# The scale columns of the next token tile computed one tile ahead, in the quantization of a BitNet-style FFN on eight cores

## The chip, the cores and the metric

The kernel runs on all 8 cores of one Trainium2 chip. Each core computes two of the sixteen sequences and talks to no other core. The metric is the device time of the slowest core, in microseconds (us).

## The reference

One transformer layer in pre-norm form: LayerNorm, attention with LoRA-corrected q and v, a residual; then LayerNorm, a gated feed-forward network whose weights are ternary and whose activations are rounded to 8-bit steps, and a second residual. x is 16 x 2048 x 1024 in f32, the inner width is 4096. The part that the change touches is the activation rounding ahead of the down projection:

```python
def _act_quant(x):
    scale = 127.0 / jnp.clip(jnp.max(jnp.abs(x), axis=-1, keepdims=True), 1e-05)
    xq = jnp.clip(jnp.round(x * scale), -128.0, 127.0) / scale
    return x + jax.lax.stop_gradient(xq - x)

def _bitlinear(x, w):
    return jnp.einsum('bsi,oi->bso', _act_quant(x), _weight_quant(w))

gate = jax.nn.silu(_bitlinear(x, w_gate))
up = _bitlinear(x, w_up)
return _bitlinear(gate * up, w_down)
```

Every token (a row of 4096 inner values) has one scale, worked out from the largest absolute value of its row.

## The kernel before

The program is written as one recording. `p.op(engine, ...)` appends an instruction to an engine's list; nothing reorders the list afterwards, so the order of the calls is the order on each engine. `Prog` keeps one counter per engine: an operation that reads or writes a buffer `B(...)` waits until the counter of the engine that last wrote or read it has come to the value noted there. Each engine works through its own list in order.

The work of a core has these stages. First the three FFN weights are made ternary, transposed and stored in DRAM (lines 343 to 425). Then, for each of the two sequences: LayerNorm and transposes, the q, k and v projections, attention, the output projection, and the FFN. The FFN takes the 2048 tokens in four groups of 512 (`g`), so there are 8 groups in all; a group is four tiles of 128 tokens (`k`, `GT` = 4). In a group:

- TensorE transposes the group's rounded input (line 963), then for each of eight windows of 512 inner columns (`fw`, `FW` = 8) multiplies it with the gate and the up weights (lines 993 and 1000). ScalarE applies SiLU (line 1010), VectorE multiplies gate by up into `h_sb` (line 1014) and takes the largest absolute value of the window into `hmax` (line 1021).
- Then comes the quantization of `h_sb`, lines 1026 to 1073, the loop that the change touches. For each tile `k`, VectorE computes five columns of one number per token in `colb` (lines 1032, 1035, 1037, 1040, 1042): the maximum over the eight windows, its clip at 1e-5, a 127th of it, the reciprocal `sch` of that (the scale), and `kd`, the factor for the later output. Then for each window: ScalarE multiplies by `sch` and adds a large constant that rounds (line 1048), into one of the two slots of `hq_tmp`, by turns; VectorE subtracts the constant into one of the two slots of `hq2` (line 1055); TensorE transposes four blocks of 128 into PSUM (line 1064); VectorE copies these into `hi_fm` (line 1069). That is 32 tiles in all, with 256 windows.
- `ffn_a_sv(g + 1)` prepares the input of the next group on ScalarE and VectorE, and the down projection (line 1090) streams its weights through the two slots of `dstream` (line 1080, issued by SyncE and GpSimd by turns) and multiplies. VectorE adds the result to the residual (line 1104), and GpSimd issues the stores of y (line 1111).

All instructions of a tile stand in VectorE's list ahead of those of the next tile, so a tile's five scale columns stand behind the last copy (line 1069) of the tile before it.

Of the kernel before, what the change touches and what calls it, by code (L numbers as in the profile page):

```python
# [203 lines left out]
def build_program(cfg):  # L204
# [10 lines left out]
    GT = G // 128  # L215
# [28 lines left out]
    p = Prog(nc)  # L244
    bufs = {}

    def B(*key):
        if key not in bufs:
            bufs[key] = Buf(str(key))
        return bufs[key]  # L250
# [42 lines left out]
    colb = sb.alloc("colb", [128, 64], F32)  # L293
# [7 lines left out]
    def pbuf(i):  # L301
        return B("psum", i)
# [3 lines left out]
         reads=[B("cst")], writes=[B("eyebf")])  # L306
# [5 lines left out]
    for nm, dst, src, pd in [("aq", blkaq, BLKAQ, 128), ("av", blkav, BLKAV, 128),  # L312
# [3 lines left out]
              writes=[B("cst")])  # L316
        p.op("vector", (lambda d_, s_: lambda e: e.tensor_copy(d_[:], s_))(dst, stg),
             reads=[B("cst")], writes=[B("blk", nm)])
# [245 lines left out]
    for s in range(BL):  # L564
# [20 lines left out]
        for ti in range(KT):  # L585
            if ti + 1 < KT:
                ln_st[ti + 1] = ln1_a(ti + 1)
            xs, bh = ln_st.pop(ti)
# [5 lines left out]
                reads=bh + [brs, bxt], writes=[bxt])  # L594
# [6 lines left out]
        for fc in range(FCH):  # L601
# [7 lines left out]
                  writes=[bwb])  # L609
            for cc in range(CC):  # L610
                for tw in range(NQW):
# [6 lines left out]
                         reads=[bwb, B("xn1")], writes=[pbuf(tw % 4)])  # L618
            for tw in range(NQW):
# [7 lines left out]
                else:  # L627
# [4 lines left out]
                    if jv == 1 and tw == 0:  # L632
# [5 lines left out]
                     reads=[pbuf(tw % 4), B("bqkv")], writes=[bd] + xdep)  # L638
            if fc >= 2 * CC:
# [40 lines left out]
                for hh in range(2):  # L680
                    h = 2 * j + hh
                    for k0 in range(0, KT, 8):
                        kn = min(8, KT - k0)
                        pi = 6 + (k0 // 8) % 2
                        for ki in range(kn):
# [9 lines left out]
                                 reads=[bv, B("eyebf")], writes=[pbuf(pi)])  # L695
# [5 lines left out]
                             reads=[pbuf(pi)], writes=[B("vtm", h)])  # L701
        p.op("vector", lambda e: e.memset(v_tm[:, :, :, 64:65], 1.0),
             writes=[B("vtm_ones")])
# [45 lines left out]
        def make_evac(j, qw, ob):  # L749
            def _emit():  # L750
# [32 lines left out]
             reads=[], writes=[B("den"), B("vch")])  # L783

        for j in range(CC):
            hA, hB = 2 * j, 2 * j + 1
            for qw in range(NQW):
# [15 lines left out]
                for kt in range(KT):  # L803
# [6 lines left out]
                         reads=[B("k", j), B("q", j, qw)], writes=[pbuf(pa)])  # L810
# [5 lines left out]
                         reads=[B("k", j), B("q", j, qw)], writes=[pbuf(pa + 1)])  # L816
# [4 lines left out]
                         reads=[pbuf(pa), pbuf(pa + 1), B("exps", kt % 3)],  # L821
                         writes=[B("exps", kt % 3)])
# [7 lines left out]
            if j == min(3, CC - 1):  # L830
                p.dma("sync",
                      lambda e: e.dma_start(out=bcsel_sb[0:32, :], in_=BCSEL),
                      writes=[B("bcsel")] +
# [3 lines left out]
             reads=[B("den")], writes=[B("den")])  # L837
        for j in range(CC):
            for qw in range(NQW):
# [9 lines left out]
                     reads=[B("bcsel"), B("den")], writes=[pbuf(bk)])  # L849
# [5 lines left out]
                     reads=[pbuf(bk), B("ofm", j)], writes=[B("ofm", j)])  # L855
        p.fence()
        for c8 in range(CC):
# [5 lines left out]
                  writes=[B("wpb")])  # L863
        for ti in range(KT):
# [5 lines left out]
                  writes=[B("x2h", ti, 0)])  # L870
# [4 lines left out]
                  writes=[B("x2h", ti, 1)])  # L875
# [3 lines left out]
                 reads=[B("bprojb"), B("x2h", ti, 0), B("x2h", ti, 1),  # L879
                        B("x2", ti)],  # L880
                 writes=[B("x2", ti)])
            for half in range(CH):
                ph = (2 * ti + half) % 4
                for cc in range(CC):
# [6 lines left out]
                         reads=[B("ofm", cc), B("wpb")], writes=[pbuf(ph)])  # L891
# [4 lines left out]
                     reads=[pbuf(ph), B("x2", ti)], writes=[B("x2", ti)])  # L896
# [78 lines left out]
        for g in range(NG):  # L975
            ffn_a_tr(g)
            FWB = 1
            for fw in range(FW):
# [3 lines left out]
                if fin == 0:  # L982
                    for sl, scr, qn in ((0, SGT, "sync"), (1, SUT, "gpsimd")):
# [5 lines left out]
                              writes=[B("ts", fp, sl)])  # L989
                for k in range(GT):  # L990
                    for cc in range(CC):
# [6 lines left out]
                             reads=[B("xifm", k), B("ts", fp, 0)], writes=[pbuf(k)])  # L998
# [6 lines left out]
                             reads=[B("xifm", k), B("ts", fp, 1)], writes=[pbuf(4 + k)])  # L1005
                for k in range(GT):
# [5 lines left out]
                         reads=[pbuf(k), B("gus", k), B("silu")], writes=[B("silu")])  # L1012
# [5 lines left out]
                         reads=[pbuf(4 + k), B("gus", k), B("silu")],  # L1018
                         writes=[B("h", k)])
# [3 lines left out]
                             h_sb[:, k_, f_ * FWS:(f_ + 1) * FWS],  # L1023
                             AX.X, ALU.max, apply_absolute_value=True))(k, fw),
                         reads=[B("h", k), B("hmax", k)], writes=[B("hmax", k)])
            for k in range(GT):
                mxh = colb[:, 36 + k:37 + k]
                ivh = colb[:, 40 + k:41 + k]
                sch = colb[:, 44 + k:45 + k]
                kd = colb[:, 48 + k:49 + k]  # L1030
                bh = B("hcols", k)
                p.op("vector", (lambda k_, m_: lambda e: e.tensor_reduce(
                    m_, hmax[:, k_, 0:FW], AX.X, ALU.max))(k, mxh),
                    reads=[B("hmax", k), bh], writes=[bh])
                p.op("vector", (lambda m_: lambda e: e.tensor_scalar_max(
                    m_, m_, 1e-5))(mxh), reads=[bh], writes=[bh])
                p.op("vector", (lambda i_, m_: lambda e: e.tensor_scalar(
                    i_, m_, 1.0 / 127, None, ALU.mult))(ivh, mxh),
                    reads=[bh], writes=[bh])
                p.op("vector", (lambda s_, i_: lambda e: e.reciprocal(s_, i_))(sch, ivh),  # L1040
                     reads=[bh], writes=[bh])
                p.op("vector", (lambda d_, i_: lambda e: e.tensor_scalar(
                    d_, i_, mean_d, None, ALU.mult))(kd, ivh),
                    reads=[bh, B("mean", "d")], writes=[B("kd", k)])
                for fw in range(FW):
                    fpar = fw % 2
                    p.op("scalar",
                         (lambda k_, f_, s_, fp_: lambda e: e.activation(  # L1048
                             hq_tmp[:, fp_, 0:FWS],
                             h_sb[:, k_, f_ * FWS:(f_ + 1) * FWS],  # L1050
                             AF.Identity, scale=s_, bias=magic_col))(k, fw, sch, fpar),
                         reads=[B("h", k), bh, B("magic"), B("hqt", fpar)],
                         writes=[B("hqt", fpar)])
                    p.op("vector",
                         (lambda f_, fp_: lambda e: e.tensor_scalar(  # L1055
                             hq2[:, fp_, 0:FWS], hq_tmp[:, fp_, 0:FWS],
                             MAGIC, None, ALU.subtract))(fw, fpar),
                         reads=[B("hqt", fpar), B("hq2", fpar)],
                         writes=[B("hq2", fpar)])
                    gn = FWS // 128  # L1060
                    pi = 6 + fpar
                    for gi in range(gn):
                        p.op("tensor",
                             (lambda i_, o_: lambda e: e.transpose(o_, i_, eyebf[:]))(  # L1064
                                 hq2[:, fpar, gi * 128:(gi + 1) * 128],
                                 PB[pi][:, gi * 128:(gi + 1) * 128]),
                             reads=[B("hq2", fpar), B("eyebf")], writes=[pbuf(pi)])
                    p.op("vector",
                         (lambda o_, i_, g_: lambda e: e.tensor_copy(o_, i_))(
                             hi_fm[:, fw * 4:fw * 4 + gn, k * 128:(k + 1) * 128],  # L1070
                             PB[pi][:, 0:gn * 128].rearrange("p (a b) -> p a b", a=gn),
                             gn),
                         reads=[pbuf(pi)], writes=[B("hifm")])
            if g + 1 < NG:
                ffn_a_sv(g + 1)
            for fb in range(0, FI, 3):
# [6 lines left out]
                      writes=[B("ds", di)])  # L1083
                for fi in range(nfi):
                    gfi = fb + fi
                    for k in range(GT):
                        for half in range(CH):
# [7 lines left out]
                                 reads=[B("hifm"), B("ds", di)],  # L1095
                                 writes=[pbuf(pk % 8)])
            outs = []
            for k in range(GT):
                ti = g * GT + k
                kd = colb[:, 48 + k:49 + k]  # L1100
                for half in range(CH):
# [5 lines left out]
                         reads=[pbuf(pk % 8), B("kd", k), B("x2", ti)],  # L1107
                         writes=[B("x2", ti)])
# [69 lines left out]
```

How the kernel before makes its waits and increments, by code:

```python
                        def _f(eng):  # L150
                            waited = {}
                            for waits, emitf, inc_sem, inc_val in ops:
                                for sem, val in waits.items():
                                    if waited.get(sem, 0) < val:
                                        eng.wait_ge(sems[sem], val)
                                        waited[sem] = val
                                if emitf is not None:
                                    inst = emitf(eng)
                                    inst.then_inc(
                                        sems[inc_sem],
                                        16 if inc_sem.startswith("d_") else 1)
```

## Time and profile before

| what | value |
|---|---|
| median of the runs | 5454.74 us (two runs: 5458.69 and 5450.78) |
| the profiled execution | 5453.75 us |
| its span, first to last instruction, slowest core (core 6) | 5452.2 us |
| spans of the eight cores | 5410.4 to 5452.2 us |
| PE busy | 3507.9 us, 64% of the span |
| PE weight loads busy | 1373.8 us, 25% |
| ScalarE (ACT) busy | 1923.6 us, 35% |
| VectorE (DVE) busy | 1686.8 us, 31% |
| GpSimd (POOL) busy | 232.1 us, 4% |
| mean granted TensorE clock of core 6 | 0.835 |

The span is one profiled execution on the core that took longest; it lies 1.55 us under that execution's own time. Busy time is a sum over stages whose limits differ, so the shares alone don't say what bounds a stage. In the rows of the trace, "idle before" is the time in which an engine stood still ahead of an instruction, followed by what ended that time. A granted clock of 1.00 is 2.4 GHz and 0.50 is 1.2 GHz.

### The profile page before, as it was taken

The numbers are of one execution on the slowest core, as the hardware profiler recorded it, in microseconds if no ns is written. First come the engines' busy times: TensorE is split into PE (matmuls) and PEld (weight loads), VectorE is DVE, ScalarE is ACT, GpSimd is POOL, SyncE is SP. The second block draws the span as 40 slices with busy tenths as digits, with TensorE's granted clock in tenths as the row PEclk, the third lists the DMA queues.
The fourth block names the chain that finished last, engine by engine and source line by source line (L and its number), as shares of the span: only waits on it lengthen the run. The fifth ranks groups of instructions, "written<-read, shape, count | busy, mean of one in ns | idle before, by whom it ended". The sixth has DMA issues, their size and how long they took to land.

```text
span 5452.2 us, 50161 instructions; the slowest of 8 cores (5410.4 to 5452.2 us)
## 1 busy us (share of the span) xinstructions
PE 3507.9 (64%) x15494; PEld 1373.8 (25%) x15494; DVE 1686.8 (31%) x3187; ACT 1923.6 (35%) x2456; POOL 232.1 (4%) x293
## 2 busy tenths in 40 slices
PE   0111218678888657778686347688887676868685
PEld 0110113212222223333333123212121233333342
DVE  4455520121111244343433210221111354343432
ACT  0211222247777212222322122267777023131311
POOL 0000100000000000000000000000000000000000
PEclk9999999668888678888797678678888587979797
DMA  5556513100000223324242322000000321415141
GB/s 186 186 186 228 161 48 30 12 1 4 8 4 5 40 69 105 114 88 128 74 143 68 96 40 23 7 3 4 8 4 4 77 89 64 155 58 166 54 154 66
DMA packets 232724, 403.44 MB, mean 74 GB/s; under 512 B 78992, under 2 KB 144720, under 8 KB 230352
## 3 DMA queue, kind: packets, MB, share of 16 engines
q0 software_dynamic: 105616, 161.76, 11.5%
q1 hardware_dynamic: 108224, 171.34, 10.1%
q10 hardware_dynamic: 18624, 67.11, 3.9%
q8 instruction: 133, 2.18, 0.2%
q14 instruction: 127, 1.04, 0.1%
HBM read 370.81 MB, written 41.94 MB: 76 GB/s over the span
## 4 chain that ended last, share of the span: by engine, by line
PE 53%; DMA 16%; DVE 14%; ACT 8%; issue 8%; DVEq 1%; ACTq 0%; SPq 0%; POOLq 0%
PE ps_all L794 9%; PE ps_all L1000 8%; PE ps_all L993 8%; PE ps_all L613 6%; PE ps_all L1090 6%; PE ps_all L806 5%; DMA dstream<-s_dT 3%; PE ps_all L1064 3%; ACT exps L818 3%; DMA xstage<-x 2%; PE ps_all L886 2%; DVE hq L1055 2%; PE ps_all L844 2%; DMA wp_st<-w_gate 2%; DMA den_all<-o_tmp 2%
## 5 line engine op out<-in xcount | busy, mean ns | idle before, releaser
L818 ACT ACTIVATE exps<-ps_all 128x1024 bf16<-128x1024 f32 x1024 | 973.8, 1046 | 276.2 <-PE ps_all L812 263.0
L794 PE MATMUL ps_all<-exps,v_tm 128*65 128x512 bf16 x2048 | 725.1, 434 | 218.9 <-DVE o_tmp L763 124.1
L1000 PE MATMUL ps_all<-tstream,xi_fm 128*128 128x512 bf16 x2048 | 785.6, 384 | 58.4 <-DMA tstream<-s_uT 58.4
L993 PE MATMUL ps_all<-tstream,xi_fm 128*128 128x512 bf16 x2048 | 786.8, 384 | 0.0
L1090 PE MATMUL ps_all<-dstream,hi_fm 128*128 128x512 bf16 x2048 | 468.5, 390 | 32.9 <-DMA dstream<-s_dT 25.0
L812 PE MATMUL ps_all<-q_fm,k_fm 64*128 64x512 bf16 x1024 | 417.7, 428 | 0.0
L613 PE MATMUL ps_all<-xn_fm,wst_b 128*128 128x512 bf16 x1536 | 391.7, 408 | 39.8 <-ACT k_fm L635 23.9
L806 PE MATMUL ps_all<-q_fm,k_fm 64*128 64x512 bf16 x1024 | 416.9, 427 | 0.0
L1010 ACT ACTIVATE silu_t<-ps_all,colb 128x512 f32<-128x512 f32 x256 | 176.0, 687 | 676.7 <-PE ps_all L993 676.6
L1064 PE MATMUL ps_all<-eyebf,hq 128*128 128x128 bf16 x1024 | 149.7, 301 | 354.2 <-DVE hq L1055 354.2
L1014 DVE SCALAR_TENSOR_TENSOR h_sb<-ps_all,colb,silu_t 128x512 bf16<-128x512 f32 x256 | 192.2, 751 | 579.8 <-ACT silu_t L1010 465.2
L759 DVE CAST o_fm<-ps_all 64x512 bf16<-64x512 f32 x64 | 43.7, 682 | 998.5 <-PE ps_all L794 998.5
L402 PE MATMUL ps_all<-eyebf,wp_tn 128*128 128x128 bf16 x768 | 99.6, 305 | 333.9 <-DVE wp_tn L392 327.6
L1048 ACT ACTIVATE hq_tmp<-h_sb,wcols,colb 128x512 f32<-128x512 bf16 x256 | 203.8, 811 | 269.9 <-DVE hq L1055 133.8
L794 PEld LDWEIGHTS ps_all<-exps,v_tm 128*65 128x65 bf16 x2048 | 158.3, 116 | 552.4 <-issue 552.4
L1000 PEld LDWEIGHTS ps_all<-tstream,xi_fm 128*128 128x128 bf16 x2048 | 202.4, 99 | 308.5 <-issue 72.5
L1090 PEld LDWEIGHTS ps_all<-dstream,hi_fm 128*128 128x128 bf16 x2048 | 202.5, 100 | 297.0 <-issue 76.6
L993 PEld LDWEIGHTS ps_all<-tstream,xi_fm 128*128 128x128 bf16 x2048 | 202.6, 99 | 245.6 <-issue 10.0
L386 ACT ACTIVATE wp_q<-wp_st,wcols 128x1024 f32<-128x1024 f32 (+1 forms) x72 | 109.7, 1524 | 415.6 <-DVE wp_tn L392 144.7
L613 PEld LDWEIGHTS ps_all<-xn_fm,wst_b 128*128 128x128 bf16 x1536 | 155.7, 104 | 269.8 <-issue 131.3
L545 PE MATMUL ps_all<-eyebf,xn1t 128*128 128x128 bf16 x256 | 32.4, 306 | 294.9 <-ACT xn1t L592 276.8
L670 DVE SCALAR_TENSOR_TENSOR v_ch<-ps_all,v_ch 128x512 bf16<-128x512 f32 x64 | 44.3, 691 | 570.0 <-ACT t_sb L655 452.2
(105 smaller groups left out, 3139.0 us busy)
## 6 DMA issues: line engine op xcount, KB each, us to landing
tstream<-s_gT SPq DMA_DIRECT2D x64, 1024.0 KB, 5.6
tstream<-s_uT POOLq DMA_DIRECT2D x64, 1024.0 KB, 8.2
dstream<-s_dT SPq DMA_DIRECT2D x40, 768.0 KB, 4.6
dstream<-s_dT POOLq DMA_DIRECT2D x40, 768.0 KB, 5.1
wp_st<-w_gate ACTq DMA_DIRECT2D x4, 4096.0 KB, 24.0
wp_st<-w_gate SPq DMA_DIRECT2D x4, 4096.0 KB, 16.7
wp_st<-w_up SPq DMA_DIRECT2D x4, 4096.0 KB, 24.1
wp_st<-w_up ACTq DMA_DIRECT2D x4, 4096.0 KB, 24.5
```

The lines of the kernel that those rows point to most:

```text
L613: (lambda l_, r_, t_, st_, sp_: lambda e: e.matmul(PS[:, t_, 0:QWS], l_, r_, start=st_, stop=sp_))(wb[:, cc, :], xn1_fm[:, cc, tw * QWS:(t ...
L794: (lambda l_, r_, po_, st_, sp_: lambda e: e.matmul(PS[0:65, po_, 0:QWS], l_, r_, start=st_, stop=sp_))(v_tm[:, kt, h, 0:65], exps[:, kt % ...
L806: (lambda l_, r_, pa_: lambda e: e.matmul(PS[:, pa_, 0:QWS], l_, r_, start=True, stop=True))(k_fm[0:64, j, kt * 128:(kt + 1) * 128], q_fm[ ...
L812: (lambda l_, r_, pa_: lambda e: e.matmul(PS[:, pa_ + 1, 0:QWS], l_, r_, start=True, stop=True))(k_fm[64:128, j, kt * 128:(kt + 1) * 128], ...
L818: (lambda d_, s_: lambda e: e.activation(d_, s_, AF.Exp, scale=ASCALE))(exps[:, kt % 3, :, :], PS[:, pa:pa + 2, 0:QWS]),
L993: (lambda l_, r_, k_, st_, sp_: lambda e: e.matmul(PS[:, k_, 0:FWS], l_, r_, start=st_, stop=sp_))(xi_fm[:, cc, k * 128:(k + 1) * 128], ts ...
L1000: (lambda l_, r_, k_, st_, sp_: lambda e: e.matmul(PS[:, 4 + k_, 0:FWS], l_, r_, start=st_, stop=sp_))(xi_fm[:, cc, k * 128:(k + 1) * 128] ...
L1010: (lambda k_, g_: lambda e: e.activation(silu_t[:], PS[:, k_, 0:FWS], AF.Silu, scale=g_))(k, gs),
L1014: (lambda d_, k_, u_: lambda e: e.scalar_tensor_tensor(d_, PS[:, 4 + k_, 0:FWS], u_, silu_t[:], ALU.mult, ALU.mult))(h_sb[:, k, fw * FWS:( ...
L1048: (lambda k_, f_, s_, fp_: lambda e: e.activation(hq_tmp[:, fp_, 0:FWS], h_sb[:, k_, f_ * FWS:(f_ + 1) * FWS], AF.Identity, scale=s_, bias ...
L1064: (lambda i_, o_: lambda e: e.transpose(o_, i_, eyebf[:]))(hq2[:, fpar, gi * 128:(gi + 1) * 128], PB[pi][:, gi * 128:(gi + 1) * 128]),
L1090: (lambda l_, r_, pk_, st_, sp_: lambda e: e.matmul(PS[:, pk_, 0:CHW], l_, r_, start=st_, stop=sp_))(hi_fm[:, gfi, k * 128:(k + 1) * 128], ...
```

## The change

The five scale instructions become a function `hq_scales(k)`. The function is called for tile 0 ahead of the tile loop, and inside the loop for tile `k + 1` ahead of the work on tile `k`. No instruction is added or removed; `kd`, `sch` and the other columns keep a place of their own for each tile. Lines behind the function move down by seven (1048, 1055, 1064, 1069 and 1090 become 1055, 1062, 1071, 1076 and 1097).

```diff
-            for k in range(GT):
+            def hq_scales(k):
                 mxh = colb[:, 36 + k:37 + k]
                 ivh = colb[:, 40 + k:41 + k]
                 sch = colb[:, 44 + k:45 + k]
...
-                p.op("vector", (lambda s_, i_: lambda e: e.reciprocal(s_, i_))(sch, ivh),
-                     reads=[bh], writes=[bh])
+                p.op("vector", (lambda s_, i_: lambda e: e.reciprocal(s_, i_))(
+                    sch, ivh), reads=[bh], writes=[bh])
                 p.op("vector", (lambda d_, i_: lambda e: e.tensor_scalar(
                     d_, i_, mean_d, None, ALU.mult))(kd, ivh),
                     reads=[bh, B("mean", "d")], writes=[B("kd", k)])
+
+            hq_scales(0)
+            for k in range(GT):
+                if k + 1 < GT:
+                    hq_scales(k + 1)
+                sch = colb[:, 44 + k:45 + k]
+                bh = B("hcols", k)
                 for fw in range(FW):
                     fpar = fw % 2
                     p.op("scalar",
```

VectorE's list where a group's quantization begins, before the change: the last maximum of the windows, the scale columns of tile 0, then its first window (`hq_90` is the slot tensor `hq2`).

```order
L1021 TENSOR_REDUCE hmax<-h_sb 128x1
L1032 TENSOR_REDUCE colb<-hmax 128x1
L1035 TENSOR_SCALAR colb<-colb 128x1
L1037 TENSOR_SCALAR colb<-colb 128x1
L1040 RECIPROCAL colb<-colb 128x1
L1042 TENSOR_SCALAR colb<-colb,wcols 128x1
L1055 TENSOR_SCALAR hq_90<-hq_tmp 128x512
L1069 COPY hi_fm<-ps_all 128x4x128
```

The same place with the change: the columns of tile 0 and behind them those of tile 1.

```order
L1032 TENSOR_REDUCE colb<-hmax 128x1
L1035 TENSOR_SCALAR colb<-colb 128x1
L1037 TENSOR_SCALAR colb<-colb 128x1
L1040 RECIPROCAL colb<-colb 128x1
L1042 TENSOR_SCALAR colb<-colb,wcols 128x1
L1032 TENSOR_REDUCE colb<-hmax 128x1
L1035 TENSOR_SCALAR colb<-colb 128x1
L1037 TENSOR_SCALAR colb<-colb 128x1
L1040 RECIPROCAL colb<-colb 128x1
L1042 TENSOR_SCALAR colb<-colb,wcols 128x1
L1062 TENSOR_SCALAR hq_90<-hq_tmp 128x512
L1076 COPY hi_fm<-ps_all 128x4x128
```

Five instructions now stand between the columns of tile 0 and its first subtraction. At the borders from tile 0 to 1 and from tile 1 to 2 the list reads as before, but the five instructions are those of the tile after the next one. The third border, from tile 2 to tile 3, before the change:

```order
L1055 TENSOR_SCALAR hq_90<-hq_tmp 128x512
L1069 COPY hi_fm<-ps_all 128x4x128
L1032 TENSOR_REDUCE colb<-hmax 128x1
L1035 TENSOR_SCALAR colb<-colb 128x1
L1037 TENSOR_SCALAR colb<-colb 128x1
L1040 RECIPROCAL colb<-colb 128x1
L1042 TENSOR_SCALAR colb<-colb,wcols 128x1
L1055 TENSOR_SCALAR hq_90<-hq_tmp 128x512
```

And with the change, the last two windows of tile 2 and the first of tile 3:

```order
L1062 TENSOR_SCALAR hq_90<-hq_tmp 128x512
L1076 COPY hi_fm<-ps_all 128x4x128
L1062 TENSOR_SCALAR hq_90<-hq_tmp 128x512
L1076 COPY hi_fm<-ps_all 128x4x128
L1062 TENSOR_SCALAR hq_90<-hq_tmp 128x512
```

Nothing stands between the tiles there any more. The lists of ScalarE, TensorE and the DMA queues are in the same order as before.

## Rows read from the trace of the kernel before

**Rows 1.** The page, part 4: the chain that ended last, by engine.
```profile
PE 53%; DMA 16%; DVE 14%; ACT 8%; issue 8%; DVEq 1%; ACTq 0%; SPq 0%; POOLq 0%
```

**Rows 2.** Groups by line: busy us, mean ns; idle us before them, and its releasers.
```profile
L1090 PE MATMUL ps_all<-dstream,hi_fm 128*128 128x512 bf16 x2048 | 468.5, 390 | 32.9 <-DMA dstream<-s_dT 25.0 <-DVE colb L495 5.8 <-DVE hi_fm L1069 1.9
...
L1048 ACT ACTIVATE hq_tmp<-h_sb,wcols,colb 128x512 f32<-128x512 bf16 x256 | 203.8, 811 | 269.9 <-DVE hq L1055 133.8 <-DVE colb L1040 130.7 <-DVE colb L1042 5.1
...
L1055 DVE TENSOR_SCALAR hq<-hq_tmp 128x512 bf16<-128x512 f32 x256 | 107.2, 419 | 23.9 <-ACT hq_tmp L1048 23.7
```

**Rows 3.** Busy time in the first and last of the eight quantization stages.
```profile
core 6: us, PE busy (x) PEld busy (x) DVE busy (x) ACT busy (x) POOL busy (x), PEclk, DMA share, GB/s
2142.60:2204.80 62.20, 18.71 (x128) 11.15 (x129) 28.09 (x87) 28.25 (x40) 0.00 (x0) 0.51 0.00 1
...
5321.00:5383.30 62.30, 18.62 (x128) 11.06 (x129) 28.63 (x86) 25.47 (x32) 0.00 (x0) 0.53 0.00 1
```

**Rows 4.** Timeline, start of the quantization in the fifth group: start, duration, engine, instruction.
```profile
4549.84 2.31 ACT L1048 ACTIVATE hq_tmp<-h_sb,wcols,colb 128x512 f32<-128x512 bf16 x3 [2.59 <-DVE colb L1040]
4549.86 0.21 DVE L1042 TENSOR_SCALAR colb<-colb,wcols 128x1 f32<-128x1 f32 x1
4550.76 0.43 DVE L1055 TENSOR_SCALAR hq<-hq_tmp 128x512 bf16<-128x512 f32 x1 [0.69 <-ACT hq_tmp L1048]
```

**Rows 5.** Timeline, the border from tile 0 to tile 1 of that group.
```profile
4563.67 0.42 DVE L1069 COPY hi_fm<-ps_all 128x512 bf16<-128x512 bf16 x1 [0.91 <-PE ps_all L1064]
4564.01 0.15 DVE L1032 TENSOR_REDUCE colb<-hmax 128x1 f32<-128x8 f32 x1
...
4565.06 0.21 DVE L1042 TENSOR_SCALAR colb<-colb,wcols 128x1 f32<-128x1 f32 x1
4565.10 2.31 ACT L1048 ACTIVATE hq_tmp<-h_sb,wcols,colb 128x512 f32<-128x512 bf16 x3 [4.70 <-DVE colb L1040]
4566.02 0.43 DVE L1055 TENSOR_SCALAR hq<-hq_tmp 128x512 bf16<-128x512 f32 x1 [0.75 <-ACT hq_tmp L1048]
...
4566.59 0.58 PE L1064 MATMUL ps_all<-eyebf,hq 128*128 128x128 bf16 x4 [3.09 <-DVE hq L1055]
...
4567.62 0.42 DVE L1055 TENSOR_SCALAR hq<-hq_tmp 128x512 bf16<-128x512 f32 x1
...
4568.19 0.81 ACT L1048 ACTIVATE hq_tmp<-h_sb,wcols,colb 128x512 f32<-128x512 bf16 x1 [0.78 <-DVE hq L1055]
4568.94 0.42 DVE L1069 COPY hi_fm<-ps_all 128x512 bf16<-128x512 bf16 x1 [0.90 <-PE ps_all L1064]
4569.28 0.42 DVE L1055 TENSOR_SCALAR hq<-hq_tmp 128x512 bf16<-128x512 f32 x1
```

**Rows 6.** Timeline of VectorE behind that stage: two hand-offs between small instructions.
```profile
4612.24 0.15 DVE L512 TENSOR_SCALAR colb<-colb 128x1 f32<-128x1 f32 x1
4612.35 0.16 DVE L495 TENSOR_TENSOR colb<-colb 128x1 f32<-128x1 f32 x1
...
4620.69 0.21 DVE L948 TENSOR_SCALAR colb<-colb,wcols 128x1 f32<-128x1 f32 x1
4621.00 0.21 DVE L951 TENSOR_SCALAR colb<-colb,wcols 128x1 f32<-128x1 f32 x1
```

**Rows 7.** Busy time and PEclk of that quantization stage; columns as in rows 3.
```profile
4549.70:4610.20 60.50, 18.72 (x128) 11.14 (x128) 27.38 (x83) 28.25 (x40) 0.00 (x0) 0.50 0.00 0
```

**Rows 8.** TensorE's input transposes in the second group: the timeline, and the window's PEclk.
```profile
2269.18 0.38 PE L963 MATMUL ps_all<-eyebf,xi_stash 128*128 128x128 bf16 x4 [4.05 <-DVE x L1104]
...
2269.10:2269.80 0.70, 0.38 (x4) 0.24 (x4) 0.67 (x1) 0.00 (x0) 0.36 (x1) 0.95 0.81 35
```

**Rows 9.** The chain in order of time: pieces that are loads of the down projection.
```profile
2244.32 6.69 DMA dstream<-s_dT
...
3028.87 4.89 DMA dstream<-s_dT
```

**Rows 10.** Core 7 in the window of rows 7; columns as in rows 3.
```profile
4549.00:4610.00 61.00, 41.46 (x201) 19.48 (x202) 31.30 (x92) 27.98 (x48) 1.49 (x2) 0.74 0.20 65
```

## The prediction

> **What bounds the kernel now.** I read the page first, part 4 (the chain that ended last), then the groups by line, then the stages as windows, and last the timeline at the two places where the change moves instructions. In the chain TensorE has 53%, DMA 16%, VectorE 14% and ScalarE 8% [rows 1]: no single engine bounds the program, each stage has its own bound. The reader should look for the stage in which lines 1032 to 1069 run, because only there is the order different. It comes eight times, each time some 62 us long, together about 500 us, and in it no engine is busy for half of the time: TensorE 18.7 us, VectorE 28 us, ScalarE 25 to 28 us [rows 3]. So this stage is a chain of hand-overs between engines, and what counts is which wait ends last in it.
>
> Inside a tile the chain is VectorE, TensorE, VectorE: the subtraction (line 1055) releases the four transposes, these release the copy (line 1069), and the next subtraction stands behind the copy in VectorE's list. Two subtractions start 1.66 us apart (4567.62 and 4569.28), and a subtraction follows the copy after 0.34 us (4568.94 to 4569.28) without waiting for anything [rows 5]. ScalarE is ahead here: the activation at 4568.19 takes 0.81 us and is needed two windows later. Its wait of 133.8 us on the subtraction [rows 2] is a wait for a free slot of `hq_tmp` and costs nothing.
>
> Between two tiles it is different. The last copy starts at 4563.67, the five scale instructions run from 4564.01 to 4565.06 (start of the first to start of the last), ScalarE starts the next tile's activation only at 4565.10, after 4.70 us of idleness, and VectorE then stands 0.75 us waiting for it, until 4566.02 [rows 5]. ScalarE's wait for the reciprocal of line 1040 is 130.7 us in all (with the 5.1 us on line 1042, all 32 tiles), but most of it is time in which VectorE and TensorE finish the tile. What the end feels is VectorE's wait for the activation: 23.7 us over the 32 tiles [rows 2].
>
> **The change part by part.** Nothing is added or removed; the 160 small instructions keep their durations. What moves is the moment at which they stand in VectorE's way, and the moment at which ScalarE may start. There is no DMA among the moved instructions, no other queue is passed, and the lists of ScalarE, TensorE and the queues are the same.
>
> With the change, the scale of tile k+1 exists long before tile k ends. ScalarE's first activation of tile k+1 then waits only for its slot, which the subtraction of window 6 of tile k frees, and the second one for that of window 7. So the 0.8 us of activation lie beside VectorE's and TensorE's last window, and the data of tile k+1 are ready when VectorE gets there.
>
> I need one duration that the trace does not show: how soon the subtraction starts behind line 1042 when it waits for nothing. Line 1042 takes 0.21 us. A copy of 0.42 us is followed after 0.34 [rows 5], an instruction of 0.15 us by an independent one after 0.11 [rows 6]; both start some 0.04 to 0.08 before the end. So I take 0.14 us. The upper bound is the pair of lines 948 and 951, where the second waits for the first: 0.31 us [rows 6].
>
> - Start of a group. Line 1042 of tile 0 starts at 4549.86 [rows 4]. Tile 1's first small instruction follows at 4550.00, its last 1.05 us later at 4551.05 (the spacing of rows 5), and the first subtraction 0.14 behind that, at 4551.19. Now it starts at 4550.76 [rows 4]. It becomes 0.43 us later: five small instructions take 1.19 us, of which 0.76 were waiting anyway, covered by the first activation.
> - Borders 0 to 1 and 1 to 2. The list still has five small instructions between copy and subtraction. The subtraction starts 0.14 behind 4565.06, at 4565.20, and not at 4566.02 [rows 5]: 0.82 us earlier, twice 1.64.
> - Border 2 to 3. Nothing stands between any more: the subtraction starts at 4563.67 + 0.34 = 4564.01 and not at 4566.02, 2.01 us earlier.
>
> Sum for a group: 1.64 + 2.01 - 0.43 = 3.22 us; for eight groups 25.8 us. The cross-check from the other side: 23.7 us of VectorE's waits [rows 2], and 32 times 0.07 us of overlap between neighbours that a wait prevents, 2.2 us, make 25.9.
>
> One term goes the other way. After a waited-for start, the first two subtractions of a tile are 1.60 us apart (4566.02 and 4567.62), the later ones 1.66 [rows 5]. If ScalarE's new position makes all intervals 1.66, the 24 borders lose 24 x 0.06 = 1.4 us. It may be none or, with the group starts, 1.9; I take 1.4. That leaves 24.4 us.
>
> Where the stall goes, what is late next? The next bound is VectorE's own list together with the transposes, the rhythm of 1.66 us, which the change doesn't touch. ScalarE's third activation of tile 0 now starts later, because the first subtraction does, by 0.43 us; it is needed two rhythms later, so it stays covered. TensorE waits 3.09 us at a border anyway [rows 5]. Behind the stage the down projection starts when the last copy is done; its first loads have long landed, and each later load is released by TensorE, so the whole rest of the group moves forward as a block. I charge nothing there.
>
> Bounds of the sum: with hand-offs of 0.31 instead of 0.14, 32 x 0.17 = 5.4 us less, and with 1.9 for the rhythm, the gain is 18.5 us; with hand-offs of 0.13 and no loss of rhythm it is 26.1.
>
> The Trainium skill has a sentence on such hand-offs. In "VectorE: DVE Perf Modes", section "The DRAIN you can't avoid", it says that the next op does not start until the pipe is empty, and it adds that a next op which is not held starts earlier. By the first half, a hand-off behind line 1042 would last its full 0.21 us, the gain would be 32 x 0.07 = 2.2 us smaller, and the time 5432.5 us. The trace sides with the second half: the follower starts 0.34 us after a copy of 0.42 [rows 5].
>
> On the scale of the profiled execution the forecast is 5453.75 - 24.4 = 5429.4 us. The median of the runs is 1.0 us above that execution (5454.74), so I predict 5430 us. The two runs of before lie 8 us apart, more than any doubt in the terms above. It is a gain of 0.45%. About 2% is what a measurement of this kernel can tell from no change, so the verdict would be "same".
>
> **The rivals.**
>
> *ScalarE does not run over the border.* If something makes the first activation of a tile wait until about the last copy (4563.67 + 0.42 + 0.1 = 4564.2), the subtraction follows 0.92 us later (4565.10 to 4566.02 in rows 5), at 4565.1. Borders one and two still give 0.82, because the small instructions end later than that, but the third gives 0.9 instead of 2.0. Gain 8 x (1.64 + 0.9 - 0.43) = 16.9 us, less 1.4: 5439 us. Against it: the only waits noted for the activation are the scale and the slot, and both are early.
>
> *Nothing arrives at the end.* The stage's time is set by what VectorE has to do, and no instruction goes away; something later absorbs the gain. Then 5455 us. For it: VectorE's 28 us are, with ScalarE's, the largest busy time of the stage [rows 3], and they stay. Against it: 28 us of 62 are no bound, and the chain of waits shown in rows 5 has no slack. The Trainium skill speaks for this rival: "VectorE: DVE Perf Modes", section "Rules for kernel authors", advises for chained ops to minimize their count, not their semaphores. Taken as a rule for this stage it makes the change worth nothing; here the removed wait is on another engine, and the trace shows it as idle time.
>
> *The transfers of the down projection get slower* (the side of a slower kernel). The chain goes through loads of `dstream`, of which the pieces on the chain last from 4.89 to 6.69 us [rows 9]. Starting each down projection some us earlier could bring its loads beside other cores' streams. With four such pieces per down projection on the chain, 32 in all, the gain of 24.4 is eaten at 0.76 us more per piece; if the short ones rise to the longest, by 1.4 to 1.8 us, say 1.4, the loss is 45 us and the time 5430 + 45 = 5475 us. Against it: the cores are out of step already. While core 6 quantizes, core 7 has 201 matmul instructions and its DMA engines a share of 0.20 [rows 7, 10], so a shift by 3 us meets the same mixture.
>
> *TensorE's clock rises in the quantization.* It is 0.50 there, the 1.2 GHz level [rows 7]; the pauses of over 3 us at the borders disappear or shrink, and TensorE's share of the stage grows from about 31% to 32.5%. Four transposes took 0.38 us at a granted 0.95 [rows 8] against 0.58 here [rows 5]. 256 times 0.2 us would be 51 us more gain: 5379 us. Against it: inside a tile, where the pauses are only 1.1 us, the clock does not rise either, in any stage of rows 3.
>
> **How the numbers follow.** Forecast 0.76; ScalarE not ahead 0.08; nothing arrives 0.06; slower transfers 0.05; clock 0.05. The forecast's own range is 5422 to 5438 (its bounds 5429 and 5436 by the sum, and some 7 us of difference between runs). The range 5418 to 5445 takes in the second case and leaves out "nothing arrives", the slower transfers and the clock, 0.16 in all. No case but the tail of the last two passes 2% (109 us): faster 0.01, same 0.98, slower 0.01.
>
> **What would show it.** In the profile of the changed kernel: the wait of the subtraction for the activation falls from 23.7 us to nearly 0; the activation's wait on line 1040 stays only for 8 group starts; the first subtraction of a group starts about 1.3 us behind tile 0's line 1042 and not 0.9; at the first two borders copy to subtraction is about 1.5 us instead of 2.35, at the third 0.34; each quantization stage is about 3 us shorter. The forecast is wrong if ScalarE still starts behind the copy, if the interval inside a tile leaves 1.66 us, if PEclk leaves 0.50 in the stage, or if TensorE's waits for `dstream` (25.0 us now [rows 2]) grow by more than a few us.

## The result, and the profile after

The changed kernel took 5435.73 us (median of 31 runs, 5423.16 to 5497.57); the kernel before, measured beside it, took 5466.92 us (median of 29 runs, 5449.42 to 5531.87). The ratio is 0.9947, with a 95% interval of 0.9928 to 0.9965: faster by 0.53%, which by the mark of 2% counts as the same. The forecast gain was 24.4 us or 0.45%, inside the interval (0.35 to 0.72%).

A total that moves by half a per cent says little about causes. In the profiled execution of the changed kernel cores 4 to 7 had a lower granted clock than cores 0 to 3 (0.829 against 0.837), so its slowest core (core 7, 5447.8 us) is only 4.4 us under that of before. Cores 0 to 3, with a clock like that of before, have a median span of 5409.6 us against 5435.0: 25.4 us less, though the single cores of one execution lie some 30 us apart.

The groups by line of the changed kernel (core 7, busy us, mean ns, idle us before and its releasers). Lines 1055, 1062 and 1097 are the former 1048, 1055 and 1090.

```profile
L1097 PE MATMUL ps_all<-dstream,hi_fm 128*128 128x512 bf16 x2048 | 466.2, 389 | 32.0 <-DMA dstream<-s_dT 24.2 <-DVE colb L495 5.8 <-DVE hi_fm L1076 1.9
...
L1055 ACT ACTIVATE hq_tmp<-h_sb,wcols,colb 128x512 f32<-128x512 bf16 x256 | 207.2, 812 | 241.7 <-DVE hq L1062 219.9 <-DVE colb L1040 21.8
...
L1062 DVE TENSOR_SCALAR hq<-hq_tmp 128x512 bf16<-128x512 f32 x256 | 106.9, 418 | 0.1
```

The reader should compare the last row with [rows 2]: the wait of the subtraction for the activation was 23.7 us and is gone (0.1). ScalarE's wait for the reciprocal (line 1040) fell from 130.7 to 21.8 us, and a query of line 1055 counts 8 such waits where there were 31: only the group starts are left. ScalarE idles nearly as long as before, but now for the slots (219.9), which costs nothing. The down projection's waits for its loads are as before, 24.2 against 25.0.

The start of the quantization in the fifth group, from the timeline (start, duration, engine, instruction):

```profile
4558.35 1.52 ACT L1055 ACTIVATE hq_tmp<-h_sb,wcols,colb 128x512 f32<-128x512 bf16 x2 [2.59 <-DVE colb L1040]
4558.36 0.21 DVE L1042 TENSOR_SCALAR colb<-colb,wcols 128x1 f32<-128x1 f32 x1
4558.49 0.15 DVE L1032 TENSOR_REDUCE colb<-hmax 128x1 f32<-128x8 f32 x1
...
4559.54 0.21 DVE L1042 TENSOR_SCALAR colb<-colb,wcols 128x1 f32<-128x1 f32 x1
4559.67 0.42 DVE L1062 TENSOR_SCALAR hq<-hq_tmp 128x512 bf16<-128x512 f32 x1
```

From tile 0's last small instruction to the first subtraction it is 1.31 us now, 0.90 in [rows 4]: 0.41 later. The hand-off that the trace of before did not show is here twice, 4558.36 to 4558.49 and 4559.54 to 4559.67: 0.13 us, for an instruction of 0.21. Over all groups and cores the step from line 1042 to the first subtraction went from 0.91 to 1.31 us, 0.40 longer.

The border from tile 0 to tile 1, which answers to [rows 5]:

```profile
4571.82 0.81 ACT L1055 ACTIVATE hq_tmp<-h_sb,wcols,colb 128x512 f32<-128x512 bf16 x1 [0.85 <-DVE hq L1062]
4572.58 0.42 DVE L1076 COPY hi_fm<-ps_all 128x512 bf16<-128x512 bf16 x1 [0.91 <-PE ps_all L1071]
4572.92 0.15 DVE L1032 TENSOR_REDUCE colb<-hmax 128x1 f32<-128x8 f32 x1
...
4574.10 0.42 DVE L1062 TENSOR_SCALAR hq<-hq_tmp 128x512 bf16<-128x512 f32 x1
4574.66 0.58 PE L1071 MATMUL ps_all<-eyebf,hq 128*128 128x128 bf16 x4 [2.26 <-DVE hq L1062]
```

ScalarE starts its last activation ahead of the border at 4571.82, before the last copy: it is already the second one of the next tile. Copy to subtraction is 1.52 us, it was 2.35. The second border has the same list, but in this group it takes 1.71 us, because line 1042 starts 0.46 us behind line 1040 and not 0.27:

```profile
4587.01 0.42 DVE L1076 COPY hi_fm<-ps_all 128x512 bf16<-128x512 bf16 x1 [0.91 <-PE ps_all L1071]
...
4588.13 0.16 DVE L1040 RECIPROCAL colb<-colb 128x1 f32<-128x1 f32 x1
4588.59 0.21 DVE L1042 TENSOR_SCALAR colb<-colb,wcols 128x1 f32<-128x1 f32 x1 [0.29 <-DVE colb L1040]
4588.72 0.42 DVE L1062 TENSOR_SCALAR hq<-hq_tmp 128x512 bf16<-128x512 f32 x1
```

Such a late start comes at the second border of groups 5 to 8, on all eight cores, and costs about 0.2 or about 0.36 us; groups 1 to 4 have none there. And the third border, from tile 2 to tile 3:

```profile
4601.62 0.43 DVE L1076 COPY hi_fm<-ps_all 128x512 bf16<-128x512 bf16 x1 [0.91 <-PE ps_all L1071]
4601.96 0.42 DVE L1062 TENSOR_SCALAR hq<-hq_tmp 128x512 bf16<-128x512 f32 x1
4602.53 0.58 PE L1071 MATMUL ps_all<-eyebf,hq 128*128 128x128 bf16 x4 [1.08 <-DVE hq L1062]
```

0.34 us from copy to subtraction: in the timeline the border can't be told from the middle of a tile.

Because the total has a scatter of many microseconds, I use one number for all comparisons below: the **stage length**, from the end of a group's last multiplication into `h_sb` to the end of its last copy into `hi_fm`, worked out from the starts and durations in the trace, as the mean over the 8 stages of all 8 cores. The means of the single cores lie within 0.15 us of each other in every run. Before the change it is 62.05 us, after it 58.95: 3.10 us, times eight 24.8 us. That is the saving in the stages. What is left of a core's span without its eight stages did not move: the median of cores 0 to 3 is 4938.8 us before and 4938.0 after. Single cores differ in it by tens of us (4913.8 to 4955.8 before), so a change of a few us elsewhere can't be excluded.

### The profile page after: what moved, and what is told of

It is laid out like the page before. It is cut to its first block, busy times and chain, and to the rows that moved or that the text cites. A ratio compares the mean times of both kernels' runs of the same rounds, so it can differ in the third digit from the quotient of the medians.

```text
span 5447.8 us, 50193 instructions; the slowest of 8 cores (5389.5 to 5447.8 us)
## 1 busy us (share of the span) xinstructions
PE 3550.6 (65%) x15494; PEld 1381.7 (25%) x15494; DVE 1678.6 (31%) x3187; ACT 1926.9 (35%) x2456; POOL 234.8 (4%) x293
## 4 chain that ended last, share of the span: by engine, by line
PE 53%; DMA 16%; DVE 14%; issue 8%; ACT 8%; DVEq 1%; ACTq 0%; SPq 0%; POOLq 0%
PE ps_all L794 9%; PE ps_all L1000 8%; PE ps_all L993 8%; PE ps_all L613 6%; PE ps_all L1097 6%; PE ps_all L806 5%; DMA dstream<-s_dT 3%; ACT exps L818 3%; PE ps_all L1071 3%; PE ps_all L886 2%; DMA xstage<-x 2%; PE ps_all L844 2%; DVE hq L1062 2%; DMA wp_st<-w_gate 2%; DMA den_all<-o_tmp 2%
## 5 line engine op out<-in xcount | busy, mean ns | idle before, releaser
L1097 PE MATMUL ps_all<-dstream,hi_fm 128*128 128x512 bf16 x2048 | 466.2, 389 | 32.0 <-DMA dstream<-s_dT 24.2
L613 PE MATMUL ps_all<-xn_fm,wst_b 128*128 128x512 bf16 x1536 | 414.3, 425 | 35.3 <-ACT k_fm L635 20.5
L1055 ACT ACTIVATE hq_tmp<-h_sb,wcols,colb 128x512 f32<-128x512 bf16 x256 | 207.2, 812 | 241.7 <-DVE hq L1062 219.9
```

Of the source, the lines that this page charges most:

```text
L613: (lambda l_, r_, t_, st_, sp_: lambda e: e.matmul(PS[:, t_, 0:QWS], l_, r_, start=st_, stop=sp_))(wb[:, cc, :], xn1_fm[:, cc, tw * QWS:(t ...
L1055: (lambda k_, f_, s_, fp_: lambda e: e.activation(hq_tmp[:, fp_, 0:FWS], h_sb[:, k_, f_ * FWS:(f_ + 1) * FWS], AF.Identity, scale=s_, bias ...
L1097: (lambda l_, r_, pk_, st_, sp_: lambda e: e.matmul(PS[:, pk_, 0:CHW], l_, r_, start=st_, stop=sp_))(hi_fm[:, gfi, k * 128:(k + 1) * 128], ...
```

## The experiments

Each kernel was measured together with the kernel before on the same chip; the ratio stands with its 95% interval. The diffs are against the changed kernel unless said otherwise.

### The changed kernel again

No edit.

> The changed kernel itself, as the yardstick for the runs beside it. The length of a quantization stage (from the end of a group's last multiplication into h_sb to the end of its last copy into hi_fm, mean of the 64 stages of all cores) was 62.05 us before and 58.95 us after. Theory (the gain lies wholly in these eight stages, 25 us): 58.9 to 59.0 again, total 0.4 to 0.6% below the kernel before. Rival (part of the 29 us by which the medians of the first measurement differ lies elsewhere, through clock or transfers): the total falls by more than the eight stages do, again.

Measured: stage length 58.95 us, to the hundredth the first value. The totals (5486.92 us beside 5489.51) can't be compared, since the five executions alone spread from 5430.03 to 5503.14 us. So the second half of the question, whether more than the stages became faster, was not answered by this run. The lowest times of the first measurement differ by 26.3 us (5449.42 and 5423.16), the eight stages by 24.8. I see no sign of a gain elsewhere; the 29 us between the ratio's midpoint and 1 lie within its interval of 19 to 39 us.

### All scales in front

```diff
-            hq_scales(0)
             for k in range(GT):
-                if k + 1 < GT:
-                    hq_scales(k + 1)
+                hq_scales(k)
+            for k in range(GT):
                 sch = colb[:, 44 + k:45 + k]
```

> All four tiles' scale columns ahead of the first tile. Theory: the first subtraction of a group comes 0.43 + 2 x 1.18 = 2.8 us later than before the change, each of the three borders gives 2.01 us: the same sum as the change, stage 58.8 to 59.1 us, total as the changed kernel. Only how long VectorE's list is counts, since every small instruction still stands in it at a time when nothing else could run. Rival (what pays is the distance between a scale and its use, or each tile's place): a stage that differs from 58.95 by more than 0.5 us.

Measured: stage length 59.01 us, total ratio 0.9961 (0.9921 to 1.0002). The stage tells more than the total: it differs from the changed kernel's 58.95 by 0.06 us. The head pays 2.65 us (2.8 had been expected), the three borders return 6.05, and inside the tiles 0.37 is lost. So it doesn't matter how far ahead a scale is computed, once ScalarE need not wait for it; what counts is how long small instructions stand in VectorE's list where nothing else of VectorE's could run.

### The wait put back

```diff
-                         reads=[B("h", k), bh, B("magic"), B("hqt", fpar)],
+                         reads=[B("h", k), bh, B("magic"), B("hqt", fpar)] + (
+                             [B("hifm")] if k > 0 and fw == 0 else []) + (
+                             [B("kd", k + 1)] if 0 < k < GT - 1 and fw == 0 else []),
```

> The changed order of VectorE, but the first activation of tiles 1 to 3 waits for the last copy of the tile before, and in tiles 1 and 2 also for the five small instructions that now stand there. Theory (it is ScalarE running ahead over the border that pays): at the first two borders the subtraction is 0.25 us later than before the change, at the third 0.9 us earlier, the head 0.43 later: stage about 62.1 us, no gain, total within 0.1% of the kernel before. Rival (the place of the small instructions on VectorE pays by itself): 59 to 60 us.

Measured: stage length 62.47 us, ratio 0.9992 (0.9955 to 1.0029). VectorE's list is word for word that of the changed kernel, and the whole gain is gone. This is the experiment that decides between the theory (ScalarE's waits) and the rival that the new place of the small instructions pays by itself (59 to 60 us). The stage is even 0.4 us longer than the 62.1 I had worked out. A second border of this kernel in the timeline shows part of the reason:

```profile
4577.04 0.42 DVE L1078 COPY hi_fm<-ps_all 128x512 bf16<-128x512 bf16 x1 [0.90 <-PE ps_all L1073]
...
4578.15 0.16 DVE L1040 RECIPROCAL colb<-colb 128x1 f32<-128x1 f32 x1
4578.63 0.21 DVE L1042 TENSOR_SCALAR colb<-colb,wcols 128x1 f32<-128x1 f32 x1 [0.31 <-DVE colb L1040]
4579.91 0.43 DVE L1064 TENSOR_SCALAR hq<-hq_tmp 128x512 bf16<-128x512 f32 x1 [1.07 <-ACT hq_tmp L1055]
```

VectorE waits 1.07 us for the activation again. From line 1042 to the subtraction it is 1.28 us at both first borders of every group; before the change it was 0.96 [rows 5], so the wait for line 1042 costs 0.32 and not the 0.25 expected. Twice that difference is 0.14 us per stage. Another 0.14 is the late small instruction of the second border (here line 1042, 0.48 us behind line 1040): it stands in the same places as in the changed kernel, groups 5 to 8, with about the same lengths. The rest of the 0.4 is made up of smaller differences.

### Only the wait for the copy put back

```diff
-                         reads=[B("h", k), bh, B("magic"), B("hqt", fpar)],
+                         reads=[B("h", k), bh, B("magic"), B("hqt", fpar)] + (
+                             [B("hifm")] if k > 0 and fw == 0 else []),
```

> The changed kernel, but the first activation of tiles 1 to 3 waits for the last copy of the tile before (and for nothing else). One look, for the stage's length. Theory: at the first two borders the activation (from 0.5 us behind the copy's start, 0.92 us until the subtraction may start) just ends before the small instructions do, so nothing is lost; at the third the subtraction comes 1.1 us later than with the change: stage 58.95 + 1.1 = 60.0 to 60.2 us. Rival (any wait that ties ScalarE to the tile before costs its 0.9 us at each border): 61.6 us.

Measured in one execution: stage length 60.14 us. This was one of the prediction's rivals, made into a kernel. At the first two borders ScalarE's 0.92 us just fit beside the small instructions, at the third they don't. The subtraction's whole wait for the activation in this kernel is 8.8 us, which shared among the eight third borders is 1.1 us each, the amount expected there.

This splits the saving. Of the 3.10 us per stage, 1.91 are there even when ScalarE starts only behind the last copy: they come from the small instructions no longer standing between the copy and the activation. Running ahead over the border adds the other 1.19, all of it at the third border.

### The small instructions spread over the windows

```diff
-            hq_scales(0)
+            for step in hq_steps(0):
+                step()
             for k in range(GT):
-                if k + 1 < GT:
-                    hq_scales(k + 1)
+                ahead = hq_steps(k + 1) if k + 1 < GT else []
...
                          reads=[B("hqt", fpar), B("hq2", fpar)],
                          writes=[B("hq2", fpar)])
+                    if ahead and fw > 0:
+                        ahead.pop(0)()
```

`hq_steps(k)` returns the five operations of `hq_scales(k)` as a list.

> The five small instructions of tile k+1 are put one by one behind the subtractions of windows 1 to 5 of tile k, where VectorE stands 0.9 us waiting for the transposes; tile 0's stay in front. The count of VectorE's instructions is the same. Theory (VectorE's order and its waits set the stage): the head is as before, all three borders give 2.01 us, less 0.06 each: 62.05 - 5.85 = 56.2 us per stage, total 47 us under the kernel before, 0.86%, and 22 us under the changed one. Rival (the number of VectorE's instructions sets the time, wherever they stand): 58.9 us as the changed kernel or longer, because each small instruction delays a copy.

Measured: stage length 56.15 us against 56.2 expected, total 5400.71 us, ratio 0.9898 (0.9878 to 0.9917): about 1% faster, under the mark of 2%. The timeline of VectorE in the first group shows two windows, one with a small instruction in it (line 1043, the former 1042) and one without:

```profile
2168.05 0.42 DVE L1063 TENSOR_SCALAR hq<-hq_tmp 128x512 bf16<-128x512 f32 x1
2168.38 0.21 DVE L1043 TENSOR_SCALAR colb<-colb,wcols 128x1 f32<-128x1 f32 x1
2169.38 0.42 DVE L1079 COPY hi_fm<-ps_all 128x512 bf16<-128x512 bf16 x1 [0.79 <-PE ps_all L1074]
2169.72 0.42 DVE L1063 TENSOR_SCALAR hq<-hq_tmp 128x512 bf16<-128x512 f32 x1
2171.05 0.42 DVE L1079 COPY hi_fm<-ps_all 128x512 bf16<-128x512 bf16 x1 [0.91 <-PE ps_all L1074]
```

From subtraction to copy it is 1.33 us in both. The 0.21 us of work lie in a pause of 0.91, and 0.79 of the pause are left, since the small instruction starts before the subtraction ends. So the number of VectorE's instructions does not set this stage's time; the same instructions cost 1.2 us when they stand together between two tiles, and nothing in this pause. The rule of the Trainium skill that the prediction had set against the change ("VectorE: DVE Perf Modes", section "Rules for kernel authors": minimize the count of chained ops) does not carry over to a stage that waits for another engine.

### The copies one window later

The pause itself is the next thing. In the next three kernels the copy of a window's transposes stands behind the next window's subtraction, so that VectorE has work while TensorE transposes. The core of the edit:

```diff
-                    p.op("vector",
-                         (lambda o_, i_, g_: lambda e: e.tensor_copy(o_, i_))(
+                    if late:
+                        late.pop()()
+
+                    def copy_out(k=k, fw=fw, pi=pi, gn=gn):
+                        p.op("vector",
+                             (lambda o_, i_, g_: lambda e: e.tensor_copy(o_, i_))(
...
+                    late.append(copy_out)
+            late.pop()()
```

First on the kernel before the change:

> The kernel before the change, but in VectorE's list each copy of transposes stands one window later, behind the next window's subtraction, so that VectorE no longer waits out the transposes between a window's two instructions. Scales as before the change. Theory (the stage is a chain of hand-overs, 1.66 us per window, of which 0.83 can lie beside each other): 0.83 us per window inside a tile and a border that costs 2 to 3 us: stage about 37 us against 62.05, total 190 to 210 us (3.7%) under the kernel before. Rival (the stage is bound by the transposes at the low clock or by the activation's slots): 1.2 us per window or more, stage over 45 us.

Then on the changed kernel:

> The same late copies on the changed kernel, scales one tile ahead and all five together in front of the tile. Theory: as piped_before inside a tile, but the two first borders only add the 1.2 us of the small instructions and the third adds nothing: stage 31 to 34 us, 3 to 6 us less than piped_before, so that the change is worth more on the faster loop than the 3.1 us it is worth on the slow one. Rival (ScalarE is now the bound, and its 0.81 us per window leave it no time to run ahead): the change is worth less than 3.1 us per stage.

And together with the spread small instructions:

> Late copies and the small instructions spread over windows 1 to 5. Theory by the sum of durations: 56.2 - 31 x 0.83 = 30.5 us per stage if VectorE has 0.13 us to spare per window for a small instruction, 32 if it has not; total 5455 - 8 x 31 = 5205 us, 4.5% under the kernel before. Rival (there is no idle time left on VectorE to hide small instructions in, so spreading them gives nothing): the same stage as piped_after, or longer.

Measured:

| kernel | stage length, us | expected | total, us | ratio to the kernel before |
|---|---|---|---|---|
| late copies, scales as before | 36.44 | 37 | 5291.0 | 0.9603 (0.9523 to 0.9683) |
| late copies, scales one tile ahead | 33.10 | 31 to 34 | 5232.04 | 0.9541 (0.9484 to 0.9597) |
| late copies, scales spread | 30.41 | 30.5 | 5205.48 | 0.9509 (0.9450 to 0.9567) |

The look-ahead is worth 3.34 us per stage on the fast loop, against 3.10 on the slow one. My expectation (3 to 6 us, and more than 3.1) was met barely; both rivals, that ScalarE has no time to run ahead and that VectorE has no idle time to hide small instructions in, are out. Spreading gives another 2.7 us per stage, as on the slow loop (2.8). VectorE's timeline on the changed kernel with late copies:

```profile
2155.90 0.42 DVE L1063 TENSOR_SCALAR hq<-hq_tmp 128x512 bf16<-128x512 f32 x1
2156.56 0.42 DVE L1081 COPY hi_fm<-ps_all 128x512 bf16<-128x512 bf16 x1 [0.24 <-PE ps_all L1072]
2156.90 0.42 DVE L1063 TENSOR_SCALAR hq<-hq_tmp 128x512 bf16<-128x512 f32 x1
2157.23 0.42 DVE L1081 COPY hi_fm<-ps_all 128x512 bf16<-128x512 bf16 x1
2157.57 0.42 DVE L1063 TENSOR_SCALAR hq<-hq_tmp 128x512 bf16<-128x512 f32 x1
```

Two windows take 1.67 us (2155.90 to 2157.57), the time that one took before; the intervals are 1.00 and 0.67 by turns. The stage of the best kernel as a window of its trace, first group, core 1 (columns as in [rows 3]):

```profile
2143.00:2172.50 29.50, 18.71 (x128) 11.11 (x128) 25.64 (x83) 27.05 (x38) 0.00 (x0) 0.50 0.01 1
```

VectorE is busy for 25.6 and ScalarE for 27.1 of 29.5 us, where none was busy for half of the stage in [rows 3]. So little idle time is left that these two engines are the likely next bound; no run tests that. This kernel is the fastest of the study, 4.9% under the kernel before; eight stages times 31.64 us are 253 us of it, and the ratio's interval, at 5455 us, allows 236 to 300.

## Why the prediction was right

**Where the stage is bound.** The prediction took the quantization for a chain of hand-overs in which only VectorE's wait for the activation reaches the end. With ScalarE's waits put back and VectorE's list unchanged the gain vanished (62.47 us); without them it was there with the scales one tile ahead or all in front (58.95 and 59.01). That step is shown. The spread kernel adds to it: at a border the small instructions themselves reach the end too, and another 2.8 us per stage of theirs is left in place by the change.

**The terms of the sum.** The right column is the mean over the stages of all cores.

| term, us per group | predicted | measured |
|---|---|---|
| start of the group | 0.43 later | 0.36 later |
| first border | 0.82 sooner | 0.83 sooner |
| second border | 0.82 sooner | 0.69 sooner |
| third border | 2.01 sooner | 2.04 sooner |
| inside the tiles | 0.18 lost (1.4 us in all) | 0.11 lost (0.9 us in all) |

The group start became 0.40 longer behind line 1042; the other 0.04 lie ahead of line 1042 of tile 0, where two of the eight groups have a shorter late start than before. The hand-off behind line 1042, for which the trace of before had only neighbours, was taken as 0.14 and is 0.13. The sentence of the Trainium skill that would have made it 0.21 ("VectorE: DVE Perf Modes", section "The DRAIN you can't avoid") is not what this trace shows; its addition, that an op which isn't held starts earlier, is.

**The terms that were mis-sized.** The prediction let all 24 borders lose 0.06 us because the interval of 1.60 us behind a waited-for start would become 1.66. The changed kernel still has 1.59 at the group start (4559.67 to 4561.26) and at the first two borders (4574.10 to 4575.69); only the third border, which now looks like the middle of a tile, has the longer one. That is 8 times 0.06 or 0.5 us, not 1.4. The other way, the second border gave 1.0 us less in all than its 6.6, because of the late starts in groups 5 to 8, which the trace of before doesn't have at that border. So 24.4 against 24.8 us is closer than the terms are: errors of 0.5 to 1.0 us cancelled, which is luck. The level is not as close: 5430 us was built on a median of 5454.74 from two runs, while the kernel before measured 5466.92 beside the changed one's 5435.73.

**Nothing arrives at the end.** It did arrive: 24.8 us in the stages, 25.4 us in the median span of cores 0 to 3. The rest of those spans is as long as before (4938.8 and 4938.0 us outside the stages).

**ScalarE not over the border.** Made into a kernel it gave 60.14 us per stage, that is 15.3 us of gain where the prediction had priced it at 15.5 (16.9 less 1.4). The changed kernel isn't that case: ScalarE's last two activations ahead of the border belong to the next tile.

**Slower transfers.** The waits for `dstream` are 24.2 us, before 25.0, and in the experiments 19.0 to 28.2 without relation to the stage length. No run speaks for this rival.

**The clock.** It stayed at the 1.2 GHz level in the stage: a granted 0.51 in the fifth group's stage of the changed kernel. The kernel with late and spread steps settles it: there TensorE's transposes are busy for 18.7 of 29.5 us, twice the share of before, and the granted clock is still 0.50. The Trainium skill says of the transpose mode that the full clock doesn't engage for it ("TensorE: Matmul & The Clock Gate", section "Part 4: PE-mode transpose"), and this stage agrees with its 0.50. That does not mean that a transpose never runs faster: four of them took 0.38 us at a granted 0.95 [rows 8]. Had I weighed that sentence before, the clock rival would have had a smaller chance than 0.05.

## What to carry to other kernels

Ask of a short dependent chain (here five instructions on one number per row) not how long it is but what stands beside it. Between two tiles it costs its own length plus the restart of the engine that waits for its result; one tile ahead it costs its own length; spread over pauses that another wait makes anyway it cost next to nothing here. And where no engine of a stage is busy for half of the time, look first at the order inside the inner loop: swapping two neighbours in VectorE's list was worth 25.6 us per stage, the look-ahead 3.1.

## What the runs showed of the hardware that I had not expected

- An independent VectorE instruction starts 0.04 to 0.08 us before the end of its predecessor, behind a small one as behind a large one: 0.11 us behind the start of one of 0.15 [rows 6], 0.13 behind one of 0.21, 0.33 to 0.34 behind one of 0.42.
- The first copy of a tile comes 0.07 us sooner after its transposes than later ones (a wait of 0.83 or 0.84 instead of 0.91 us, with transposes of the same 0.58 us) where small instructions stand directly ahead of the tile's first subtraction. I had put it down to waiting for ScalarE; it is there without that wait too. Nor does it come with the pause: in the kernel with only the copy's wait put back VectorE stands 1.07 us ahead of the fourth tile's first subtraction, with no small instruction there, and the copy's wait is 0.91. Its cause stays open.
- The late starts are tied to the place in the program. They hit the same instructions of the same groups on all eight cores, and again when the kernel was measured again. In VectorE's list as the trace of the changed kernel records it, with its waits counted, the late ones of the quantization stages are, counted from 0, entries 2619, 2747, 3132, 3260, 3643, 3771, 4156, 4284, 5948, 6459, 6972 and 7483: a multiple of 128 apart, within one. They start 0.12 to 0.37 us late. Moving a few instructions therefore moves these too; at the second border that cost 0.14 us per stage in the mean. Their cause stays open.
- TensorE's granted clock stays at 0.50 in a stage that is 63% busy with transposes.
